# A transformer tower on one core: the second and last attention pass reordered by units

## The diff under test

Passes 1 and 3 get an order of their own, `by_units`, on TensorE and ScalarE, and the ring's order follows it. All four V projections of the first two units go first. The product with V of a unit comes right behind the scores of the next unit. The products of units 0, 1 and 2, and ScalarE's evictions of them, come earlier in the pass. In pass 1 the scores of unit 3 stand behind the last V projections, and the product of unit 2 ahead of the transposes (`turn`). In pass 3 the scores of unit 3 stand ahead of the last two V projections and the product of unit 2 right behind them. GpSimd computes the low parts of pairs 4 and 5 ahead of the low parts of the transposed tokens (pass 1) or the first finished output rows (pass 3). Passes 0 and 2 keep their order, and VectorE's program is the same. Nothing is computed that was not computed before.

```diff
     for p in range(PASSES):
+        if p % HALVES == 1:
+            order += [*((p, "v", n) for n in range(HT)), *qk(p, 2, 3), (p, "o", 0), (p, "o", 1)]
+            order += [*qk(p, 4, 5), (p, "v", 4), (p, "v", 5), (p, "o", 2), (p, "o", 3)]
+            order += [*qk(p, 6, 7), (p, "v", 6), (p, "v", 7)]
+            if p == 1:
+                order += [(p, "o", 4), (p, "o", 5), *(("x", p, i) for i in range(HT)), ("f", 0, 0), ("f", 0, 1)]
+                order += [(p, "o", 6), (p, "o", 7)]
...
+            else:
+                order += [(p, "o", 4), (p, "o", 5), *(("int8", 0, i) for i in range(HT))]
+                order += [("product", 0, s) for s in range(D_OUT)]
+                order += [(p, "o", 6), (p, "o", 6, "b"), (p, "o", 7), (p, "o", 7, "b")]
+            continue
...
                 split_o(2)
                 split_o(3)
+                if p % HALVES == 1:
+                    split_o(4)
+                    split_o(5)
                 if p < PASSES - 1:
                     split_all(p)
                 else:
                     pool.wait_ge(act_emptied, A["scale", KD - 1] + 1)
                     finish(0)
-                split_o(4)
-                split_o(5)
+                if p % HALVES == 0:
+                    split_o(4)
+                    split_o(5)
...
+            def by_units(p, normalised):
+
+                for n in range(HT):
+                    project_v(p, n)
+                project_qk(p, 2)
+                project_qk(p, 3)
+                scores(p, 1)
+                attend(p, 0)
+                project_qk(p, 4)
+                project_qk(p, 5)
+                project_v(p, 4)
+                project_v(p, 5)
+                scores(p, 2)
+                attend(p, 1)
+                project_qk(p, 6)
+                project_qk(p, 7)
                 if p == PASSES - 1:
-                    project_v(p, 6)
+                    scores(p, 3)
+                project_v(p, 6)
                 project_v(p, 7)
                 if p < PASSES - 1:
+                    scores(p, 3)
+                attend(p, 2)
+                if p < PASSES - 1:
                     turn(p, normalised)
+
+            def finish_pass(p, fill, fill_more):
+
                 first, second = (0, 1), (2, 3)
                 if p < PASSES - 1:
                     for tiles in (first, second):
                         out_hi(p, range(4), tiles)
                         out_lo(p, range(4), tiles)
-                    attend(p, 2)
+                    if p % HALVES == 0:
+                        attend(p, 2)
                     fill()
                     attend(p, 3)
...
                     int8_product(0, 0)
                     int8_product(0, 1)
-                    attend(p, 2)
                     out_hi(p, (0, 1), second)
                     out_hi(p, (2, 3), second)
                     attend(p, 3)
...
+            def by_units(p, fill):
+                exp(p, 0)
                 empty_v(p, 0)
                 empty_v(p, 1)
                 if p == PASSES - 1:
                     centre(6, 0, 0, HT)
+                empty_v(p, 2)
+                empty_v(p, 3)
+                empty_qk(p, 2, 3)
+                empty_o(p, 0)
+                empty_qk(p, 4)
+                exp(p, 1)
+                empty_qk(p, 5)
+                empty_v(p, 4)
+                empty_v(p, 5)
+                empty_o(p, 1)
+                empty_qk(p, 6)
+                exp(p, 2)
+                empty_qk(p, 7)
+                empty_v(p, 6)
+                empty_v(p, 7)
+                empty_o(p, 2)
+                if p < PASSES - 1:
+                    empty_turn(p)
+                    exp(p, 3)
+                    fill()
+                    empty_o(p, 3)
+                else:
+                    empty_int8(0)
+                    exp(p, 3)
...
```

More of the change, by code:

```diff
@@ L80, in uses_of_a @@
     for p in range(PASSES):
+        if p % HALVES == 1:
[5 more added lines that the diff above has]
+                order += [(p, "o", 6), (p, "o", 7)]
+                order += [("f", 0, f) for f in range(2, KH)]
+                order += [("x", "ffn", i) for i in range(HT)]
+                order += [("f", 1, f) for f in range(KH)]
+                order += [("x", "layer 1", i) for i in range(HT)]
+                order += qk(2, 0, 1)
+            else:
[3 more added lines that the diff above has]
+            continue
         if p == 0:
@@ L838, in attention @@
             def attention(p, normalised, fill, fill_more):
+                if p % HALVES == 1:
+                    by_units(p, normalised)
+                    finish_pass(p, fill, fill_more)
+                    return
                 project_v(p, 0)
@@ L869, in attention @@
                 project_qk(p, 7)
-                if p < PASSES - 1:
-                    project_v(p, 6)
+                project_v(p, 6)
                 attend(p, 1)
                 scores(p, 3)
+                project_v(p, 7)
+                turn(p, normalised)
+                finish_pass(p, fill, fill_more)
+            def by_units(p, normalised):
[13 more added lines that the diff above has]
+                project_qk(p, 7)
                 if p == PASSES - 1:
-                    project_v(p, 6)
+                    scores(p, 3)
+                project_v(p, 6)
                 project_v(p, 7)
                 if p < PASSES - 1:
+                    scores(p, 3)
+                attend(p, 2)
+                if p < PASSES - 1:
                     turn(p, normalised)
+            def finish_pass(p, fill, fill_more):
                 first, second = (0, 1), (2, 3)
@@ L1101, in empty_product @@
                 ins.then_inc(act_emptied, 1)
-            def attention(p, fill):
-                if p % HALVES == 1:
-                    exp(p, 0)
+            def by_units(p, fill):
+                exp(p, 0)
                 empty_v(p, 0)
@@ L1110, in attention @@
                     centre(6, 0, 0, HT)
+                empty_v(p, 2)
[22 more added lines that the diff above has]
+                    exp(p, 3)
+                    empty_product(0, 0)
+                    empty_product(0, 1)
+                    round_o(6)
+                    round_o(7)
+            def attention(p, fill):
+                if p % HALVES == 1:
+                    by_units(p, fill)
+                    return
+                empty_v(p, 0)
+                empty_v(p, 1)
                 if p == 0:
@@ L1157, in attention @@
                     exp(p, 2)
-                if p < PASSES - 1:
-                    empty_v(p, 6)
+                empty_v(p, 6)
                 empty_o(p, 1)
-                if p == PASSES - 1:
-                    empty_v(p, 6)
                 empty_v(p, 7)
[L1164 to L1180, removed]
+                empty_turn(p)
+                exp(p, 3)
+                empty_o(p, 2)
+                fill()
+                empty_o(p, 3)
+                if p == HALVES:
+                    round_h()
+                    empty_rhs()
             def round_w1():
```

## The program it belongs to

```
def block(h):                      # first layer; the second adds ALiBi instead of NEG_MASK
    x = layernorm(h)               # 1024 tokens, 16 to an image, 256 wide
    q, k, v = x @ Wq, x @ Wk, x @ Wv          # 16 heads of 64
    s = softmax(mask(q @ k.T / 8))            # within each image
    return h + concat(s @ v) @ Wo

h = embed(x)
h = block(h)
h = h + feed_forward(layernorm(h))
h = block(h)                                   # second attention layer
h = h + int8_product(layernorm(h), rhs)
```

## Baseline

| | before |
|---|---|
| time, median of 3 | 291.49 us |
| profiled execution, its own time | 291.72 us |
| its span | 289.9 us |
| TensorE (PE) busy | 282.0 us (97%) |
| VectorE (DVE) busy | 221.0 us (76%) |
| ScalarE (ACT) busy | 170.0 us (59%) |
| GpSimd (POOL) busy | 98.6 us (34%) |
| share of PE in the chain that ended last | 85% |
| granted TensorE clock, mean | 0.999 |

### Its profile

How to read it: one execution, slowest core, us unless ns; L and a number is a source line. 1 busy time by engine, 2 the same in 40 slices (tenths; PEclk the granted TensorE clock), 3 DMA queues, 4 the chain that set the end, 5 groups by cost and what they waited for, 6 DMA issues and landing times.

```text
span 289.9 us, 7941 instructions
## 1 busy us (share of the span) xinstructions
PE 282.0 (97%) x3406; PEld 240.2 (83%) x3406; DVE 221.0 (76%) x439; ACT 170.0 (59%) x303; POOL 98.6 (34%) x112
## 2 busy tenths in 40 slices
PE   8999999999999999999999999999999999999982
PEld 7898787888798788898888888788898987888981
DVE  0479989999669887970478597999980797988775
ACT  2387775864653367737386734657737564766741
POOL 4010250307334103437132220408433310195862
PEclk9999999999999999999999999999999999999999
DMA  6999300000000000310480000000000000000112
GB/s 216 398 406 417 112 2 2 3 2 2 0 5 0 2 1 2 111 39 2 135 337 1 0 2 1 2 2 0 5 2 2 0 0 2 2 3 2 40 38 72
DMA packets 6771, 17.22 MB, mean 59 GB/s; under 512 B 1360, under 2 KB 3024, under 8 KB 6224
## 3 DMA queue, kind: packets, MB, share of 16 engines
q1 hardware_dynamic: 6736, 16.71, 15.6%
HBM read 15.66 MB, written 1.05 MB: 58 GB/s over the span
## 4 chain that ended last, share of the span: by engine, by line
PE 85%; DVE 10%; ACT 2%; issue 1%; POOL 1%; DVEq 0%; ACTq 0%; POOLq 0%
PE banks L603 47%; PE banks L674 5%; PE dslot L719 5%; PE dslot L720 5%; PE dslot L731 5%; PE dslot L652 4%; PE dslot L798 4%; DVE kept L1548 3%; PE dslot L757 2%; DVE pt L1584 2%; PE banks L573 2%; PE banks L830 1%; PE dslot L819 1%; PE dslot L820 1%; PE dslot L822 1%
## 5 line engine op out<-in xcount | busy, mean ns | idle before, releaser
L603 PE MATMUL banks<-xt,wqkv 128*128 128x512 f32 x384 | 91.4, 394 | 0.0
L603 PEld LDWEIGHTS banks<-xt,wqkv 128*128 128x128 f32 x384 | 71.7, 188 | 16.1
L603 PE MATMUL banks<-wqkv,xt 128*128 128x512 f32 x192 | 50.4, 402 | 0.0
L1584 DVE STREAM_TRANSPOSE pt<-work 32x512 f32<-32x512 f32 x64 | 45.0, 703 | 1.2
L603 PEld LDWEIGHTS banks<-wqkv,xt 128*128 128x128 f32 x192 | 34.9, 188 | 8.1
L492 POOL TENSOR_TENSOR ot_lo<-early,ot_hi 128x512 fp32r<-128x512 f32 x16 | 20.8, 1321 | 59.6 <-ACT ot_hi L1034 59.6
L492 POOL TENSOR_TENSOR ot_lo<-ot_full,ot_hi 128x512 fp32r<-128x512 f32 x14 | 18.0, 1306 | 41.9 <-ACT ot_hi L1034 41.9
L1552 DVE TENSOR_TENSOR work<-dslot,alibi 32x512 f32<-32x512 f32 x32 | 22.0, 687 | 11.4 <-PE dslot L652 10.5
L720 PE MATMUL dslot<-wo_lo,ot_hi 128*128 128x256 f32 x128 | 30.5, 278 | 0.0
L1548 DVE COPY_PREDICATED kept<-keep,dslot 32x512 f32<-32x512 uint32 x32 | 23.7, 740 | 6.9 <-PE dslot L652 6.1
L410 POOL TENSOR_TENSOR rstd<-veps,mhalf 128x4 f32<-128x4 f32 x7 | 10.1, 1440 | 49.6 <-DVE veps L1319 49.6
(11 more groups left out here) (176 smaller groups left out, 528.5 us busy)
## 6 DMA issues: line engine op xcount, KB each, us to landing
work<-wqkv_dram SPq DMA_DIRECT2D x6, 512.0 KB, 10.4
early<-wqkv_dram SPq DMA_DIRECT2D x6, 512.0 KB, 5.1
ot<-w_dram SPq DMA_DIRECT2D x2, 1024.0 KB, 16.2
early<-first_dram SPq DMA_DIRECT2D x6, 256.0 KB, 4.8
early<-patches_dram SPq DMA_DIRECT2D x2, 768.0 KB, 7.5
wo<-wo_dram SPq DMA_DIRECT2D x1, 1024.0 KB, 16.3
early<-wo_dram SPq DMA_DIRECT2D x1, 1024.0 KB, 9.5
early<-patches_dram SPq DMA_DIRECT2D x3, 256.0 KB, 6.2
```

Of the source, the lines that this page charges most:

```text
L603: mm = pe.matmul(out, lhsT(a, k), rhs(b, k), start=((k, a, b) == terms[0]), stop=((k, a, b) == terms[-1]))
L1584: last = dve.transpose(pt[rows, q % 2, :, near], S[rows, q % 2, :, :])
```

## Measured

New time over old: 1.0316, so slower.

The changed kernel took 300.67 us (median of 4, 299.87 to 301.76) against 291.41 us (291.32 to 291.66) before: a ratio of 1.0316, 95% interval 1.0292 to 1.0339, or 9.26 us more. The prediction was 298.6 us with a range of 295.3 to 300.5 us: the right direction, but 2.1 us too little and just outside the range.

A forecast was written before the change was run, and what follows sets the result against it. The prediction took TensorE to bound the kernel where the change acts, with passes 0 and 2 unchanged. Added waits of about 2.5 us in pass 1 and 4.6 us in pass 3 gave 291.5 + 7.1, about 298.6 us, range 295.3 to 300.5 us.

The forecast's parts named there:

- TensorE bounds both passes, so only its added waits count: Passes 1 and 3: the chain is almost wholly TensorE's instructions, so a new order can hardly remove waits, only add some.
- A consumer right behind its producer: Scores of unit 1 (both passes), scores of unit 3 and product of unit 2 (pass 3): four waits, about 0.8 us each.
- The bank ring: Third transpose waits for a bank about 2.1 us in pass 1; third int8 transpose about 0.9 us in pass 3.
- The 0.3 us that the forecast took off: Pass 1, third transpose: bank wait of some 0.3 us assumed in the kernel before, subtracted from the added waits.
- The product of unit 1 waits 0.5 us for the softmax in pass 3 and not in pass 1: Pass 3: VectorE needs 11.0 us for unit 1, TensorE's scores-to-scores distance is about 10.5 us, so about 0.5 us wait.
- The softmax term: Pass 3: the product of unit 1 waits about 0.5 us for VectorE's work on that unit.
- The terms given for pass 1: Pass 1: 0.8 + 2.1 - 0.3, given as about 2.5 us added.
- those for pass 3: Pass 3: 0.8 x 3 + 0.9 + 0.5 + 0.7, given as about 4.6 us added.
- The exponential of unit 3 comes late and the last product waits 0.7 us: Pass 3: unit 3's exponential queues behind later evictions, and its finish holds the last product another 0.7 us.
- The other side: End of pass 3: earlier evictions free ScalarE and GpSimd, new waits overlap, tail shortens: about 290.7 us; chance of faster 0.03.

## Afterwards

### Why the prediction was right in direction and too small

**Main cause.** The change makes the kernel 9.26 us slower because it adds waits to an engine that had none in these passes. TensorE stands for 8.56 us, in nine waits, between the start of pass 1 and the last product with V of pass 3, where the kernel before shows no wait in either reordered pass up to that product. The waits of pass 3 cost an estimated 0.1 us of overlap each on top. The largest part is the product with V of unit 2 placed directly ahead of the transposes: with that product alone put back, the two stretches were 4.3 us shorter. Moved forward alone in the kernel before, it made that kernel 6.7 us slower (298.2 us), 1.6 us of them by a lower granted clock. A V projection set between K and the scores saved 2.5 us, and GpSimd's low parts moved later 1.1 us. With all three edits the changed kernel took 292.95 us instead of 300.67 us.

**TensorE bounds both passes, so only its added waits count: right as a frame, too narrow for pass 3.** TensorE was busy for 282.0 us in both kernels, and the difference of 9.22 us between the traces lies wholly between the start of pass 1 and the last product of pass 3. But VectorE had only about 0.3 us to spare in pass 3, and its share of the chain that ended last went from 10% to 17%.

**A consumer right behind its producer costs about 0.8 us, four times: right.** The trace has 0.78 us three times for the scores behind K and 0.69 us for the product behind V. With one V projection set between K and the scores the first three went away.

**The bank ring: 2.1 us in pass 1 and 0.9 us in pass 3: right as waits, incomplete as a price.** The third transpose waited 2.00 and 0.85 us for the four evictions of the product ahead of it. What I left out is that the clock can be lower behind such a wait. In the profiled executions of three variants with the same wait the granted clock behind it was 0.71 to 0.72 over 6 us, 0.52 over 3 us and 0.77 over 6 us, and the work up to the feed-forward projections took 1.6 us longer each time (8.13, 8.12 and 8.15 us instead of 6.52 us). In the profiled execution of the change itself the clock did not fall there. Whether it did in its slowest execution (301.76 us) was not traced. The 0.3 us that the forecast took off, as lost at that bank already, is no wait in the trace of before.

**The product of unit 1 waits 0.5 us for the softmax in pass 3 and not in pass 1: this is the term that failed.** The wait was 1.72 us in pass 3 and 0.30 us in pass 1, together 1.5 us more than forecast. I took VectorE's 11.0 us for the unit from the kernel before. The change also moves the evictions of unit 0 forward, and with them GpSimd's low parts, which then ran from 249.02 to 251.57 us, on top of VectorE's subtraction of the row maximum. That subtraction took 1.84 us instead of 0.69 us. With GpSimd held back until the weights of unit 1 were done it took 0.69 us again, and the wait in pass 3 fell to 0.56 us, the 0.5 us of the forecast. In pass 1 the same edit only moved the cost: the subtraction of unit 2 took 1.64 us instead of 0.71 us, and the product of unit 2 waited 0.37 us. The Trainium skill, "SBUF — State Buffer", section "Who interferes with whom", says that a VectorE instruction with two SBUF inputs contends with a GpSimd instruction that reads SBUF. The trace agrees: 1.84 us beside GpSimd, 0.69 us without. The trace of before held the warning: the same subtraction, for unit 3 of pass 1, took 1.14 us there while GpSimd was at work.

**The rest of the miss.** The forecast loss was 7.1 us, that between the traces 9.22 us, 2.1 us more. The softmax term makes 1.5 us of the difference, the overlap lost in pass 3 0.66 us and the 0.3 us taken off in pass 1 the rest; the other waits came out 0.36 us shorter than forecast in all. The terms given for pass 1 add up to 2.6 us and those for pass 3 to 4.5 us, not 2.5 and 4.6 us, which leaves the 7.1 us as they are.

**The exponential of unit 3 comes late and the last product waits 0.7 us: right.** VectorE waited 3.52 us for that exponential instead of 0.82 us, and the last product 0.66 us. With the product of unit 2 put back behind the int8 products this wait was gone, and with that product alone moved forward in the kernel before it was there (0.65 us).

**"Four V projections first" costs by itself: missed.** The forecast charged this part only with the wait for K's eviction. On the kernel before, moving one V projection ahead of the scores of unit 1 in pass 3, with no wait for K, made the kernel 1.3 us slower (292.83 against 291.54 us). VectorE's work from these scores to the weights of the last unit fills pass 3 of the kernel before with about 0.3 us to spare. With the product of unit 2 put back, a V projection between K and the scores and GpSimd's low parts later, 1.6 us of the change's loss were left, with a wait of 0.92 us ahead of the last product, the same as in that run. How much of the 9.26 us is due to it in the full change, where TensorE's own waits and the late exponential hold the last product too, no run tells.

**The other side, 290.7 us by an earlier freed ScalarE and GpSimd: did not happen.** From the last product to the end of the span the two traces take 17.56 and 17.53 us: the earlier evictions shortened nothing there.

### What to carry to other kernels

When an engine is busy without gaps, a new order of its work has little to gain and waits to lose (here 0.2 us gained from pass 1 to pass 3 once the added waits were removed, against 9.26 us lost with them). List for each moved group what it reads and which buffer it overwrites, and count the groups left between it and the instruction that frees that. Then follow the moved evictions to the engines that consume them, since an engine off the path can land on an instruction of an engine that is on it. And measure the second busiest engine over a whole pass: if its chain fills the pass, what feeds it must not come later, even where the first engine gets no wait at that place.

### What the runs showed of the hardware

- Beside two GpSimd instructions that ran back to back, a VectorE subtraction with both inputs in SBUF ended 0.54 us after the second of them, wherever it had begun. In pass 3 of the changed kernel it began at 250.27 us, some 0.05 us before the first of the two ended, and took 1.84 us; in pass 1 it began at 104.43 us, during the second, and took 1.63 us. Without GpSimd it took 0.69 us. GpSimd's own times are rough in the profile. Beside four other GpSimd instructions, in the trace of before, the subtraction took 1.14 us and ended at 124.58 us, ahead of the last of them (125.88 us), so it is not always held to the end of a row of instructions.
- A wait of 2.0 us of TensorE, after a stretch in which it was busy nearly throughout, was followed in three profiled executions (of three variants) by a lower granted clock, and in that of the change itself by none. The four profiled executions without this wait had full clock at that place. The windows behind the wait read 0.71, 0.52 and 0.77 of full speed; in windows of half a microsecond the clock was 1.00 through nearly all of the wait and then 0.50, the lower of its two levels (1.2 and 2.4 GHz). Where it fell, the work behind the wait took 1.6 us longer, nearly as much as the wait itself.
- Two of these variants show executions in groups: 299.2 to 299.5 and 301.2 to 301.7 us for one, 296.3 and 298.2 to 298.6 us for another. One execution of each was traced, in the slower group, so that the clock makes the groups is likely and not shown. A median of four to six says little there about a difference of 1 us, while the stretches of the trace still show it.
